# Floor, guess and iteration of the inverse roots: a reduction over pairs, the guess on ScalarE

**Profiler page.** How to read it: one execution, slowest core, us unless ns; L and a number is a source line. 1 busy time by engine, 2 the same in 40 slices (tenths; PEclk the granted TensorE clock), 3 DMA queues, 4 the chain that set the end, 5 groups by cost and what they waited for, 6 DMA issues and landing times. The chain is left out here.

```text
span 4513.4 us, 129963 instructions
## 1 busy us (share of the span) xinstructions
PE 4068.2 (90%) x56144; PEld 2601.6 (58%) x56144; DVE 3318.9 (74%) x3855; ACT 2057.4 (46%) x2429; POOL 2748.9 (61%) x3481
## 2 busy tenths in 40 slices
PE   8999889999999999999867776999999999999996
PEld 4333456566666666666536663666656666666663
DVE  1575288888888888888734334888888888888883
ACT  2454245554545555555421112455555555554552
POOL 0000188777777777777614124878777777787781
PEclk9999899999999999999976556999999999999997
DMA  0000100000000000000000001000000000000000
GB/s 18 1 1 1 47 11 11 11 16 11 2 17 11 16 11 2 7 2 2 2 7 4 4 4 57 11 11 2 17 11 17 12 2 17 11 7 2 2 2 10
DMA packets 14118, 46.29 MB, mean 10 GB/s; under 512 B 3808, under 2 KB 6240, under 8 KB 11744
## 3 DMA queue, kind: packets, MB, share of 16 engines
q1 hardware_dynamic: 13536, 37.83, 2.4%
HBM read 36.78 MB, written 1.05 MB: 8 GB/s over the span
## 5 line engine op out<-in xcount | busy, mean ns | idle before, releaser
L703 POOL TENSOR_TENSOR w_qk<-w_turned 128x1024 f32<-128x1024 f32 x384 | 906.7, 2361 | 152.9 <-DVE w_turned L579 151.7
L251 PE MATMUL w_ps_qk<-w_w_qk,ZT 128*128 128x512 f32 x1536 | 764.0, 621 | 74.5 <-DVE w_turned L579 52.0
L295 PE MATMUL w_ps_y<-w_px,w_w_vo 128*128 128x128 f32 x6144 | 788.3, 277 | 6.1 <-DVE ZT L679 6.1
L295 PEld LDWEIGHTS w_ps_y<-w_px,w_w_vo 128*128 128x128 f32 x6144 | 744.1, 192 | 80.4 <-issue 76.6
L477 ACT ACTIVATE w_squares<-w_ps_qk 128x1024 f32<-128x1024 f32 x384 | 393.4, 1024 | 753.0 <-PE w_ps_qk L251 753.0
L732 POOL TENSOR_TENSOR w_qk<-w_qk,w_inv_norm 128x1024 f32<-128x1024 f32 x384 | 723.0, 1905 | 0.0
L574 DVE TENSOR_TENSOR w_turned<-w_ps_qk,w_rot_l 128x1024 f32<-128x1024 f32 x384 | 467.4, 1217 | 239.5 <-ACT w_squares L477 213.7
L740 POOL TENSOR_TENSOR w_probs<-w_probs,w_row_inv 128x1024 f32<-128x1024 f32 x192 | 365.5, 1904 | 347.1 <-DVE w_row_inv L606 346.5
L251 PEld LDWEIGHTS w_ps_qk<-w_w_qk,ZT 128*128 128x128 f32 x1536 | 281.9, 195 | 404.0 <-issue 312.0
L481 ACT ACTIVATE w_px<-w_ps_w 128x1024 f32<-128x1024 f32 x384 | 379.2, 1021 | 199.8 <-PE w_ps_w L287 199.8
L579 DVE TENSOR_TENSOR w_turned<-w_ps_qk,w_rot_l 128x1024 f32<-128x1024 f32 x384 | 466.1, 1214 | 0.0
(11 more groups left out here) (247 smaller groups left out, 6314.8 us busy)
## 6 DMA issues: line engine op xcount, KB each, us to landing
w_w_qk<-in_w_qk SPq DMA_DIRECT2D x12, 1024.0 KB, 4.8
w_w_vT<-in_w_vT SPq DMA_DIRECT2D x12, 512.0 KB, 4.1
w_w_o<-in_w_o SPq DMA_DIRECT2D x12, 512.0 KB, 5.1
w_w<-in_w SPq DMA_DIRECT2D x12, 384.0 KB, 3.2
w_w<-in_w SPq DMA_DIRECT2D x12, 192.0 KB, 3.2
XT<-in_x SPq DMA_DIRECT2D x1, 1024.0 KB, 4.8
w_rot<-in_rot SPq DMA_DIRECT2D x2, 512.0 KB, 5.7
out<-XT SPq DMA_DIRECT2D x1, 1024.0 KB, 3.9
```

Source lines behind the costliest of these rows:

```text
L251: last = nc.tensor.matmul(ps_qk[:, c, :], Z[:, T.col:T.col + P], w_qk[:, T.parity, cols], start=True, stop=True)
L295: last = nc.tensor.matmul(ps_y[:, D.t * P:(D.t + 1) * P].rearrange("p (w q) -> p w q", q=WIN), w_vo[:, D.parity, h, p, :], px[:, D.odd, :, ...
L703: nc.gpsimd.tensor_tensor(qk[:, T.odd, which, :], turned[:, which, 0, :], turned[:, which, 1, :], ALU.add).then_inc(pool_add, 1)
```

**Timings so far.**

| what | value |
| --- | --- |
| time, median of 3 runs | 4502.45 us (4500.79 to 4517.26) |
| the profiled execution's own time | 4515.56 us |
| its span | 4513.4 us |
| granted TensorE clock, mean over the span | 0.936 |
| TensorE matmul busy | 4068.2 us, 90% |
| VectorE busy | 3318.9 us, 74% |
| GpSimd busy | 2748.9 us, 61% |
| ScalarE busy | 2057.4 us, 46% |
| VectorE, the floor L654, x196 | 283.4 us, mean 1446 ns |
| ScalarE, idle before the squares L477, x384, for the projection L251 | 753.0 us |
| GpSimd, idle before L740 (probabilities), x192, mostly for the row sums' inverse L606 | 347.1 us |

**Task.**

```python
def l2norm(t):
    return t / jnp.maximum(jnp.linalg.norm(t, axis=-1, keepdims=True), 1e-12)

for i in range(6):
    # attention, 16 heads of 64, windows of 32 with the window before
    q = l2norm(q) * q_scale; k = l2norm(k) * k_scale      # q, k = shift_tokens(x) @ Wqkv
    # rotary with scale on q and 1/scale on k; sim * 8.0; mask; softmax; @ v; @ Wo; + x
    # feed-forward
    mu = x.mean(-1, keepdims=True)
    var = ((x - mu) ** 2).mean(-1, keepdims=True)
    xn = (x - mu) / jnp.sqrt(var + 1e-05) * g + bln
    # a, gate = split(xn @ W1 + b1);  a * gelu(gate) @ W2 + b2;  + x
```

**Patch.** The sums of squares get a second slot each, filled with 1e-24 once; the floor is then a maximum over each pair, by a reduction on VectorE that writes to a tile of its own. The guess from the bits moves to ScalarE (an activation that reads and writes integers). The halved value is no longer made: the iteration multiplies by the floor itself, for which the seed of the guess is changed, and the factors that this brings go to the variance (times 0.5) and to the table of rotations of q (16 for 8). `c_1_5 - newton` replaces `newton + c_1_5`, with the same number of operations on GpSimd.

```diff
-ROOT_BITS, NEWTONS = 0x5F3759DF, 3
+ROOT_BITS, NEWTONS = 0x5F3759DF - 0x400000, 3
...
-        sumsq = sb("sumsq", [P, NORMS])
+        sumsq, floor, seed = sb("sumsq", [P, NORMS, 2]), sb("floor", [P, NORMS]), sb("seed", [P, 1])
...
                 if s.up:
-                    nc.scalar.activation(warm[:], c_1_5[:, 0:1], ACT.Exp)
+                    nc.scalar.activation(warm[:], warm_in[:], ACT.Exp)
+                if s.chain is not None:
+                    act.wait_ge(dve_floor, s.chain + 1)
+                    if s.k:
+                        act.wait_ge(pool_inv, s.chain)
+                    nc.scalar.activation(bits[:], floor[:].bitcast(I32), ACT.Identity, bias=seed[:, 0:1],
+                                         scale=-0.5).then_inc(act_guess, 1)
                 if s.gate:
                     gate(s.gate, 2)
...
-                nc.vector.reduce_sum(sumsq[:, which * HEADS:(which + 1) * HEADS], squares[:, which, :]
+                nc.vector.reduce_sum(sumsq[:, which * HEADS:(which + 1) * HEADS, 0], squares[:, which, :]
...
-                    nc.vector.scalar_tensor_tensor(sumsq[:], sumsq[:], 1e-24, sumsq[:], ALU.max, ALU.max).then_inc(dve_floor, 1)
-                    dve.wait_ge(dve_floor, s.chain + 1)
-                    nc.vector.scalar_tensor_tensor(bits[:], sumsq[:].bitcast(I32), -0.5, c_seed[:], ALU.mult, ALU.add)
-                    nc.vector.scalar_tensor_tensor(halved[:], sumsq[:], -0.5, c_zero[:], ALU.mult,
-                                                   ALU.add).then_inc(dve_guess, 1)
+                    nc.vector.tensor_reduce(floor[:], sumsq[:], AXX, ALU.max).then_inc(dve_floor, 1)
...
-                pool.wait_ge(dve_guess, chain + 1)
+                pool.wait_ge(act_guess, chain + 1)
...
-                    nc.gpsimd.tensor_tensor(newton[:], newton[:], halved[:], ALU.mult).then_inc(pool_newton, 1)
+                    nc.gpsimd.tensor_tensor(newton[:], newton[:], floor[:], ALU.mult).then_inc(pool_newton, 1)
...
-                    nc.gpsimd.tensor_tensor(newton[:], newton[:], c_1_5[:], ALU.add).then_inc(pool_newton, 1)
+                    nc.gpsimd.tensor_tensor(newton[:], c_1_5[:], newton[:], ALU.subtract).then_inc(pool_newton, 1)
...
-    for s in (8.0 * scale, 1.0 / scale):
+    for s in (16.0 * scale, 1.0 / scale):
```

More of the change, by code:

```diff
@@ L165, in windowed_layers @@
         turned = sb("turned", [P, 2, 2, INNER])
-        sumsq = sb("sumsq", [P, NORMS])
+        sumsq, floor, seed = sb("sumsq", [P, NORMS, 2]), sb("floor", [P, NORMS]), sb("seed", [P, 1])
         bits = sb("bits", [P, NORMS], I32)
         newton = sb("newton", [P, NORMS])
-        halved = sb("halved", [P, NORMS])
-        c_1_5, c_zero, c_seed = sb("c_1_5", [P, NORMS]), sb("c_zero", [P, NORMS]), sb("c_seed", [P, NORMS])
+        c_1_5 = sb("c_1_5", [P, NORMS])
         inv_norm = sb("inv_norm", [P, NORMS])
@@ L182, in windowed_layers @@
         px = sb("px", [P, 2, WINS, HEADS, WIN])
-        warm = sb("warm", [P, 1])
+        warm, warm_in = sb("warm", [P, 1]), sb("warm_in", [P, 1])
         xn = sb("xn", [P, SEQ])
@@ L195, in windowed_layers @@
         act_sq, act_tq, act_tk, act_xt = sem("act_sq"), sem("act_tq"), sem("act_tk"), sem("act_xt")
-        act_px, act_exp, act_m = sem("act_px"), sem("act_exp"), sem("act_m")
+        act_px, act_exp, act_m, act_guess = sem("act_px"), sem("act_exp"), sem("act_m"), sem("act_guess")
         act_cen, act_gate, act_gelu = sem("act_cen"), sem("act_gate"), sem("act_gelu")
-        dve_turn, dve_ss, dve_floor, dve_guess = [sem(s) for s in ("dve_turn", "dve_ss", "dve_floor", "dve_guess")]
+        dve_turn, dve_ss, dve_floor = sem("dve_turn"), sem("dve_ss"), sem("dve_floor")
         dve_max, dve_sub, dve_sum, dve_inv, dve_pt = sem("dve_max"), sem("dve_sub"), sem("dve_sum"), sem("dve_inv"), sem("dve_pt")
@@ L552, in step @@
                     tokens_out(B)
+            act.wait_ge(edged, run + 1)
             walk(act, run, step)
@@ L563, in _ @@
             nc.vector.memset(ends[upper, :, 0:1], 0.0)
-            nc.vector.memset(c_zero[:], 0.0)
-            nc.vector.memset(c_seed[:], float(ROOT_BITS))
-            nc.vector.memset(sumsq[:], 1.0).then_inc(edged, 1)
+            nc.vector.memset(warm_in[:], 0.0)
+            nc.vector.memset(sumsq[:, :, 0], 1.0)
+            nc.vector.memset(sumsq[:, :, 1], 1e-24)
+            nc.vector.memset(seed[:], float(ROOT_BITS)).then_inc(edged, 1)
             dve.wait_ge(edged, run + 1)
@@ L626, in step @@
                     if s.chain_before is not None:
-                        dve.wait_ge(dve_guess, s.chain_before + 1)
+                        dve.wait_ge(dve_floor, s.chain_before + 1)
                     sum_squares(T, 0)
@@ L642, in step @@
                     dve.wait_ge(pe_var, f.m + 1)
-                    nc.vector.tensor_scalar(sumsq[:, 2 * HEADS:NORMS], ps_f[:, 0:TILES], EPS, None,
-                                            ALU.add).then_inc(dve_var, 1)
+                    nc.vector.tensor_scalar(sumsq[:, 2 * HEADS:NORMS, 0], ps_f[:, 0:TILES], EPS, 0.5,
+                                            ALU.add, ALU.mult).then_inc(dve_var, 1)
                 if T:
```

**Outcome.** The kernel now needs 1.6% less time.

The kernel after takes 4436.4 us, the median of 4 runs (4428.78 to 4440.94), against 4503.48 us before (4500.79 to 4517.26): a ratio of 0.9843, with a 95% interval of 0.9819 to 0.9868. That is about 70 us less by the ratio (the medians differ by 67.1 us), where 112 us were forecast. The span of the profiled execution went from 4513.4 to 4435.4 us, by 78.0 us, at nearly the same mean granted clock (0.936 and 0.935); the one profiled before was among the longer of its runs.

The account below looks back on a forecast made before the run. TensorE was taken to bound the two windowed stages. Its three largest waits for VectorE, 22.2 + 19.1 + 14.8 = 56.1 us per stage, were counted as gone, 112 us in both: 4502 - 112 = 4390 us, range 4345 to 4455.

Parts of the forecast that it names:

- only its idle time can be won: Second windowed stage: TensorE, busy 1422.62 of 1500 us, bounds the time; only its idle 77 us per 1500 can be won.
- the floor was held up by GpSimd's addition: VectorE's floor L654, 1446 ns in the mean for 36 columns, ended just behind GpSimd's add L703 at 3400 us.
- VectorE would be rid of about 1.5 us a step: Floor as a short reduction, L656 and L657 off VectorE: a step's work there shortens by about 1.5 us.
- GpSimd's iteration stayed off the path: GpSimd's iteration keeps twelve operations, starts a little earlier, and is followed by a wait for the row sums, 347.1 us.
- these three groups: TensorE's three largest groups of waits for VectorE's products, 22.2 + 19.1 + 14.8 us per windowed stage, counted as gone.
- this group of waits: TensorE's waits for the rotated q, third of the largest groups, 14.8 us in 18 waits, counted as gone.
- The two other groups: TensorE's waits for the hidden products and the normalised rows, 22.2 and 19.1 us among the three groups, counted as gone.
- the term of the rotated q: The 14.8 us per windowed stage that TensorE waited for the rotated q, counted as wholly won in both stages.
- The fear on the other side: ScalarE, waiting for the floor, delays feed-forward gates or copies: 0.3 us lost in 196 steps, about 4560 us; slower 0.03.

**Why the prediction was right about the direction and too high in the gain.**

Forecast were 4390 us (4345 to 4455) by way of 112 us less; measured were 4436.4 us, ratio 0.9843, some 70 us less.

The main cause of the gain: a short operation of VectorE with two inputs in SBUF, the floor over 36 columns, was held until GpSimd's addition had ended, 1446 ns in the mean, and the row maximum behind it came late: 0.85 us behind the end of the scores in the mean, 0.07 us after the change. The change leaves no operation of that kind there. With the old form of the floor put back alone, it took 1448 ns again and the kernel 4477.4 us; with only the floor changed and the guess left on VectorE, the guess took 1203 ns in place of 0.2 us and the kernel 4488.94 us; with both changed it takes 4436.4 us. With the change whole, but two sums of 1.76 us that nothing holds up put on VectorE ahead of the floor, the row maximum started 0.89 us behind the scores again and the kernel took 4509.19 us, as long as before the change. That run delays the guess too; that GpSimd's earlier iteration is no cause of its own is argued from the traces, below.

That TensorE bounds the windowed stages and only its idle time can be won was right: in the second stage it is busy 96.1% of the time after and was 94.8% before, and its waits in both stages fell by 67.8 us, of the 78.0 us by which the profiled span became shorter; its busy time fell by 11.7 us.

That the floor was held up by GpSimd's addition was right. In 192 of 196 cases the old floor ended within 0.1 us of the end of an addition, and in the other four, with no addition beside it, it took 0.20 us. The Trainium skill, page "SBUF — State Buffer", section "Who interferes with whom", states that a VectorE instruction with two SBUF inputs contends with a GpSimd instruction that reads SBUF, and that whichever comes second blocks until the first has finished. The trace agrees: the floor (both inputs in SBUF) waits for whatever is left of an addition of 2.36 us, and the sums of squares, with one input, run their usual 1.21 us while it goes on. It is the inputs and not the kind of operation: the gated products of the feed-forward, also a scalar_tensor_tensor but with one of their inputs in PSUM, took 0.74 us both in the 49 cases inside a long operation of GpSimd and in the 56 with none beside them. The other order, an addition of GpSimd that has to wait for VectorE, does not show in these traces: the longest addition took 2.38 us.

That VectorE would be rid of about 1.5 us a step was right: its busy time fell by 294.6 us in 196 chains, 1.50 us each. The new floor came at 228 ns for an estimate of 0.15 to 0.2 us, the guess on ScalarE at 325 ns for 0.25 us. GpSimd's iteration stayed off the path, as was said: its first operation waited 60.2 us for the guess where it had waited 145.0 us, and its idle time ahead of the probabilities, where it waits for the row sums' inverse in 184 of 192 steps before and 183 after, grew from 347.1 to 362.6 us. With the old floor put back it waited 145.9 us for the guess, as before, and 30 us were gained all the same.

The step that failed is "the saving exceeds the mean of each wait, so I count these three groups as gone", 112 us. It took for granted that 1.5 us less work on VectorE makes its products 1.5 us earlier, and earlier for TensorE. (The means of 0.8 to 1.2 us that it compares with also hide single waits of up to 2.8 us for the hidden products.) Two things stand in between.

The first is the end of the scores, before which the row maximum cannot start. In steps 17 to 93 of each stage it started 0.85 us behind the scores' end in the mean before, and 0.07 us after (by place in a group of four tiles 0.42, 0.71, 1.04 and 1.25 us before, and 0.04, 0.04, 0.04 and 0.17 us after). So 0.78 us of the 1.5 us could be used, and the rest became idle time of VectorE ahead of the row maximum, 174.4 us in place of 35.0 us. A step became shorter by 0.41 us in the mean (17.41 to 17.00 us between row maxima).

The second is the order of ScalarE's work. The exponentials stand behind the squares of q, and those wait for a projection that TensorE does behind the scores. Before, the squares ended later than the subtraction in 116 of the 186 steps that have both; after, in 184. In the steps that project a sequence's second tile, where 24.3 us of the waits for the rotated q lie, it was so already before, in all of 40 steps, and from the end of the scores to the end of the rotation it took 8.03 us before and 8.03 us after. The rest of these waits is mostly that of the first four steps of each stage, where the pipeline fills, 20.0 and 20.8 us. So this group of waits, 14.8 us a stage in the forecast's sum, stayed: 52.0 us and 53.1 us in both stages together. With the exponentials moved ahead of the squares in the kernel after, the rotation ended at 7.51 us in those steps, these waits fell to 26.0 us and the kernel took 4407.79 us. With that order in both kernels the rotation ended at 7.86 us before and 7.51 us after, and the change brings some 87 us (77 to 96) instead of 71 (59 to 82). The larger gain does not show as a shorter wait for the rotation, which is 27.1 us in the one and 26.0 us in the other. It shows in the wait for the copy of the turned q, which this order had raised to 74.7 us in the kernel before and which is 24.9 us in the kernel after, and in those for the hidden products (32.1 to 6.8 us) and the normalised rows (26.2 to 13.6 us).

The two other groups went for the most part, by 38.2 of 44.7 us for the hidden products and by 23.1 of 36.6 us for the normalised rows, 61 us in both stages for a forecast of 2 x 41.3 = 83 us. So the term of the rotated q was off by its whole size, 30 us, and the other two by 21 us; small groups made up a part (the copy of the turned q fell by 11.6 us, while the waits for transposed probabilities rose from 5.1 to 14.2 us).

The fear on the other side, ScalarE holding back its feed-forward work while it stands for the floor, did not come true. It stood for the floor 119.6 us in all, and the waits of TensorE for ScalarE's first gates are 3.8 us in both traces.

**What to carry to other kernels.**

The shortest, median and longest records of one short operation, the old floor:

```profile
L654 DVE SCALAR_TENSOR_TENSOR w_sumsq<-w_sumsq x196: 195/1324/2153, 558.3 to 4470.9; 128x36 f32<-128x36 f32 x196
```

Such a spread over one shape was the sign that the operation was not slow but held. Look at what ends just ahead of it on the neighbouring engine, and if the form of the operation (here two inputs in SBUF) is the reason, look at the next operation of the same form, for here the hold passed on to it until both were gone. To size what an engine's freed time brings, take for each later product the time until its other input arrives (here the end of the scores, and the squares on ScalarE), and not the freed time: it is the smaller of the two that counts.

**What the runs showed of the hardware that was not expected.**

The hold is not shared between the two engines, and what is left of it passes on to the next operation of the same form. With the floor a reduction, the next operation with two inputs in SBUF, 0.20 us when it was let run, took up to 2.32 us and 1.20 us in the mean, and ended within 0.1 us of the end of an addition in 192 of 196 cases. GpSimd's additions pay nothing for it: 2361 ns in the mean before, 2362 ns after, 2364 ns with the floor put back. And a ScalarE activation that reads and writes 36 integers a row took 325 ns, against 0.2 us for the same guess on VectorE when nothing held it, but GpSimd's addition does not hold it: it took 0.33 us inside one, and 325 or 326 ns in the mean in each of the four kernels that have it there.
